# The length of a filler that GpSimd writes in front of each gather: 256 bytes per partition in place of 384

## What was changed

The length of each filler's stretch, in bytes per partition, is 256 in place of 384. The buffer shrinks with it.

```diff
     SEQ, SPARSE = NB, NB + L * NB
     AWAKE_COLS = 4 * P
-    PAUSE = 384
+    PAUSE = 256
```

## The program it belongs to

```python
seq_embed = jnp.concatenate([emb_seq[i][seq_inputs[:, :, i]] for i in range(NB)], axis=-1)    # [2048, 40, 128]
item_embed = jnp.concatenate([emb_seq[i][item_inputs[:, i]] for i in range(NB)], axis=-1)
q = jnp.broadcast_to(item_embed[:, None, :], seq_embed.shape)
info = jnp.concatenate([q, seq_embed, q - seq_embed, q * seq_embed], axis=-1)
h = jax.nn.sigmoid(info @ att_W1 + att_b1)          # 512 -> 80
h = jax.nn.sigmoid(h @ att_W2 + att_b2)             # 80 -> 40
logits = jnp.where(mask, (h @ att_Wf + att_bf)[..., 0], NEG_INF)
user_info = jnp.einsum('bl,bld->bd', jax.nn.softmax(logits, axis=-1), seq_embed)
info_all = jnp.concatenate([user_info, item_embed, other_info], axis=-1)   # other_info: 8 dense, 3 sparse lookups
# batch norm, two layers with prelu, sigmoid of the last
```

## The kernel as it stood

| | before |
|---|---|
| median of 3 runs (lowest to highest) | 280.01 us (279.96 to 280.35) |
| the profiled execution's own time | 279.64 us |
| its span on the slowest core | 277.9 us |
| spans of the 8 cores | 276.4 to 277.9 us |
| GpSimd (POOL) busy | 236.1 us, 85% |
| TensorE matmuls (PE) busy | 143.2 us, 52% |
| VectorE busy | 60.3 us, 22% |
| ScalarE busy | 47.6 us, 17% |
| share of the DMA engines taken by the gathers' queue | 11.7% |

### Its profile

How to read it: one execution, slowest core, us unless ns; L and a number is a source line. 1 busy time by engine, 2 the same in 40 slices (tenths; PEclk the granted TensorE clock), 3 DMA queues, 4 the chain that set the end, 5 groups by cost and what they waited for, 6 DMA issues and landing times.

```text
span 277.9 us, 1491 instructions; the slowest of 8 cores (276.4 to 277.9 us)
## 1 busy us (share of the span) xinstructions
PE 143.2 (52%) x413; PEld 62.6 (23%) x415; DVE 60.3 (22%) x182; ACT 47.6 (17%) x90; POOL 236.1 (85%) x344
## 2 busy tenths in 40 slices
PE   1114562646364562636455463637456273849657
PEld 1001221221212121211312122121222132224345
DVE  4000101101010110101010113355060135401453
ACT  1000101112010101111011105112110120212323
POOL 4898898989898989898989898898989898989850
PEclk9999997557575556565575555655555777777797
DMA  3211101111111111011111111111110111011120
GB/s 90 20 24 20 24 19 24 19 23 19 24 21 23 20 22 20 21 21 21 24 19 24 19 24 19 24 21 24 20 24 19 23 19 25 19 22 23 20 17 1
DMA packets 5761, 6.28 MB, mean 23 GB/s; under 512 B 2764, under 2 KB 2904, under 8 KB 5752
## 3 DMA queue, kind: packets, MB, share of 16 engines
q0 software_dynamic: 5440, 5.58, 11.7%
q1 hardware_dynamic: 312, 0.60, 0.8%
HBM read 6.17 MB, written 0.00 MB: 22 GB/s over the span
## 4 chain that ended last, share of the span: by engine, by line
POOL 84%; issue 10%; DMA 2%; PE 2%; POOLq 0%; DVE 0%; ACT 0%
POOL hist L267 55%; POOL idle L266 26%; POOL items L267 1%; POOL sparse_rows L267 1%; DMA sparse_rows<-sparse_table,idx 1%; DMA raw<-index 1%; PE ffn L325 0%; POOLq L81 0%; PE late_bank L410 0%; PE pre L336 0%; PE early_bank L325 0%; PE late_bank L414 0%; PE turned L329 0%; PE early_bank L343 0%; ACT score L513 0%
## 5 line engine op out<-in xcount | busy, mean ns | idle before, releaser
L267 POOL DMA_INDIRECT hist<-table,idx x160 | 152.5, 953 | 26.4 <-issue 26.4
L266 POOL MEMSET idle<- 128x384 uint8 x170 | 74.0, 435 | 3.4 <-DVE idx L530 3.3
L289 PE MATMUL turned<-packed,hist 128*128 128x128 f32 x80 | 22.0, 427 | 70.6 <-DMA hist<-table,idx 70.6
L572 DVE TENSOR_TENSOR prod_t<-turned,item_t 128x512 f32<-128x512 f32 (+1 forms) x21 | 14.0, 667 | 143.2 <-ACT hist_t L436 143.2
L295 PE MATMUL pre<-hist_t,w_hist 128*80 128x512 f32 (+1 forms) x42 | 39.4, 1040 | 10.9 <-ACT hist_t L436 10.9
L297 PE MATMUL pre<-prod_t,packed 128*80 128x512 f32 (+1 forms) x42 | 35.9, 955 | 0.0
L302 PE MATMUL mid<-hidden,packed 80*64 80x256 f32 (+1 forms) x84 | 17.3, 500 | 26.2 <-ACT hidden L439 26.2
L289 PEld LDWEIGHTS turned<-packed,hist 128*128 128x128 f32 x80 | 14.1, 213 | 73.7 <-DMA hist<-table,idx 73.7
L436 ACT COPY hist_t<-turned 128x512 f32<-128x512 f32 (+1 forms) x21 | 11.9, 565 | 103.1 <-PE turned L289 103.1
L439 ACT ACTIVATE hidden<-pre,half_b 80x512 f32<-80x512 f32 (+1 forms) x21 | 13.9, 663 | 83.5 <-DVE pre L578 83.5
L578 DVE TENSOR_TENSOR pre<-pre,item_part 80x512 f32<-80x512 f32 (+1 forms) x21 | 14.1, 670 | 57.7 <-PE pre L297 57.7
(11 more groups left out here) (121 smaller groups left out, 55.7 us busy)
## 6 DMA issues: line engine op xcount, KB each, us to landing
hist<-table,idx POOLq DMA_INDIRECT x160, 2.5
packed<-weights SPq DMA_DIRECT2D x1, 448.0 KB, 4.3
raw<-index SPq DMA_DIRECT2D x1, 127.5 KB, 2.4
sparse_rows<-sparse_table,idx POOLq DMA_INDIRECT x6, 3.4
items<-table,idx POOLq DMA_INDIRECT x4, 3.3
y<-dense_t SPq DMA_DIRECT2D x2, 1.0 KB
dense_raw<-dense_t SPq DMA_DIRECT2D x1, 8.0 KB
x<-dense_t SPq DMA_DIRECT2D x1, 1.0 KB
```

The lines of the kernel that those rows point to most:

```text
L266: nc.gpsimd.memset(idle[:, next(turn_of), :], 0)
L267: gp.indirect_dma_start(rows, None, source, bass.IndirectOffsetOnAxis(ap=column, axis=0)).then_inc(landed, 16)
L289: last = nc.tensor.transpose(turned[:, j * P:(j + 1) * P], hist[:, t, (first + j) * D:(first + j + 1) * D], ident)
L572: return nc.vector.tensor_tensor(to[:, 0:size * P].rearrange("p (l b) -> p l b", b=P), source[:, 0:size * P].rearrange("p (l b) -> p l b", ...
```

## Forecast, written ahead of the run

GpSimd's pace, one gather every 1.55 us, was taken as the bound. Fillers shorter by 0.11 us, 170 times, save 19 us (up to 23), so 280.0 becomes 257 to 261 us; predicted 260 us, range 256 to 300.

## Timing with the edit

Change in run time: +16.6%.

The kernel became slower: a median of 327.2 us over 6 runs (323.9 to 333.5) against 280.15 us (279.96 to 280.54). The ratio is 1.166, 95% interval 1.163 to 1.168; it is taken from those runs alone that were not counted as disturbed, hence not exactly 327.2 / 280.15.

The account below looks back on a forecast made before the run.

Parts of the forecast that it names:

- What a filler costs: GpSimd's filler memset: about 0.87 ns for a byte, so 128 bytes fewer save 0.11 us, at most 0.135 us each.
- What that saves: Over the 170 fillers on GpSimd: 19 us, up to 23 us, giving 257 to 261 us.
- That nothing else takes over: TensorE's wait of over 3 us per step of eight gathers exceeds the step's shrinking by about 1 us.
- The way to the other side: Filler is a pause GpSimd's gather needs; each gather lengthens by say 0.25 us, giving 304 us; chance of slower 0.32.
- the edge: Gap length below which GpSimd's gathers get longer; none touched at 384 bytes, how far below not to be seen.

## Afterwards

### Why the prediction was wrong

The cause of the slower time is the pace of GpSimd's gathers. With one gather each 1.442 us in place of 1.552, two cores of one die get TensorE's "done" late, from 85 and 94 us on and until the gathers end: in eight steps in a row ScalarE's copy, which waits for it, starts 1.5 to 12.1 us late. They end at 313 and 322 us while the other six end at 258 to 262 us. With the same 256 bytes written in four pieces, so that a gather comes each 1.534 us, the kernel took 277.6 us with no slow core.

- What a filler costs: right. I had said 0.11 us for 128 bytes; the memset fell from 435 to 327 ns and the pace from 1.552 to 1.442 us.
- What that saves: right on the cores that aren't held up. I had forecast 257 to 261 us, and six cores spanned 258 to 262 us. TensorE's waits for rows fell, to 52.6 us on a clean core, and nothing else took over there.
- That nothing else takes over, because a step of eight gathers shrinks by 1 us and TensorE waits over 3 us for its rows: this step failed. On two cores TensorE's late signals took over, and the kernel took 327.2 us. I had looked at one core, the slowest, and at work and waits that the program has. The limit stands nowhere in the program: it is how fast GpSimd may issue gathers while TensorE's completions still get through in time, and it showed on some cores only.
- The way to the other side: the sense was right, that the filler is a pause with an edge below it, and the place was wrong. I had looked for the edge in the gather, which would get longer by 0.25 us and give 304 us. The gathers stayed at 951 ns, and the last packet of each ended 2.07 us after its start on the slowest core, against 2.06 us on a clean one. The price was paid by TensorE's hand-overs, of which a step has three, and it is larger: about 104 us late in all on the slowest core, which ended 63 us after a clean one. So the range ended at 300 us, and the time was 327.
- The edge was near and could not be read from the gathers, all within 951 to 962 ns. The one sign in the trace of before was that cores 4 to 7 lacked 81 to 137 of 3,433 records of semaphore updates. It was a weak sign: in the changed kernel these four lack none, and the slow cores lie on the other die; and with 32 updates more for each step, at the old pace, hundreds of records were lost and no core was slow.

What the cause is not, each by a run of its own: the addresses of the buffers (left as before, 328.8 us), the bytes that a gather moves (half, 329.4 us), its rows and descriptors (half, 344.2 us), more semaphore updates at the old pace (280.4 us), half as many rows again loaded by SyncE at the old pace (280.0 us). The last two were tried at the old pace alone, not near the edge. What is left, by elimination and not by a run that shows it, is something that a gather issued by GpSimd has once: starting it, or what it reports. Which of the two wasn't found.

The Trainium skill, DMA: Bandwidth & Descriptors (SWDGE vs HWDGE vs iDMA), says that GpSimd's DMAs have their descriptors computed by software while those of SyncE come from dedicated hardware. The runs here agree that the issuer matters so far as only GpSimd's pace had an effect. That it is the computing of descriptors they don't show: with half of them for each gather the kernel took 344.2 us.

The slow cores are those with the fewest records of semaphore updates (1,406 and 1,490 of 3,433), and their late hand-overs end when the gathers end. Whether late signals and missing records have one cause isn't shown: records were also lost without any delay, in the kernel before and with more updates at the old pace, and whether the taking of the trace has a part in the times was not tested. Why it is one die, and another in another run, stays open too.

### What to carry to other kernels

A pause on an engine that sets the pace can be more than lost time: find out what it protects before it is cut, and cut it in small steps, since here 0.03 us for each gather made 40 us of difference. When a program runs on eight cores, read the spans of all of them, and where a consumer starts microseconds after its producer ended, with "issue" or an unknown releaser in the bracket, look at what another engine does at that time. Where GpSimd issues hundreds of gathers, their pace was the limit and not their bytes or rows, so fewer and larger gathers would be the thing to try first; that wasn't tried here.

### What the runs showed of the hardware that was not expected

- A die of four cores tolerated one gather each 1.334 us (240 us in all, 37 us less than at 1.552 us), while the other die of the same run had four cores at 336 to 344 us.
- The hand-over from TensorE to ScalarE or VectorE takes 0.03 to 0.09 us as a rule and took up to 15.7 us (core 7 with gathers of 64 rows, 12.9 us on core 4 with fillers of 128 bytes), and wherever the semaphore's own update is in the trace, it stands 0.02 us ahead of the late start; that from VectorE to ScalarE stayed at 0.03 to 0.04 us on the same cores.
- GpSimd's gather takes 951 ns for 128 rows and 907 ns for 64: nearly all of it is there once for a gather.
- Memsets in a row overlap: from the end of a gather to the start of the next it took 0.52 us with 192 and 64 bytes (102.36 to 102.88), 0.59 us with four of 64 bytes (100.81 to 101.40) and 0.49 us with one of 256 bytes (100.20 to 100.69), though a memset of 64 bytes by itself is recorded with 168 ns.
